# Query projected with features on partitions, its DMA transpose dropped, keys kept block-diagonal

## The chip, the cores and the metric

The kernel runs on one core of one Trainium2 chip. The metric is the device time of one execution in microseconds (us). Three runs of the kernel before gave 718.05, 722.68 and 723.33 us; the median is 722.68 us.

## The reference, cut to what matters

x has shape (8, 1024, 512), the context (8, 64, 512): eight batches, 64 keys each, 16 heads of 32 features, and 8192 rows of x, which the kernel treats as 64 tiles of 128 rows, eight to a batch. All arithmetic is in f32.

```python
q = layernorm(x) @ Wq.T + bq          # 512 x 512
k = ctx @ Wk.T + bk
v = ctx @ Wv.T + bv
scores = einsum('bqhd,bkhd->bhqk', q, k) / sqrt(32)   # 16 heads
out = einsum('bhqk,bkhd->bqhd', softmax(scores), v)
x = x + out @ Wo.T + bo
x = x + real(ifft(fft(layernorm(x)) @ w)) + bias      # folded to one 512 x 512 product
```

## The kernel before

To come near f32 with f16 products, each operand is split into a high f16 part (ScalarE) and a low one, the rest (VectorE or GpSimd), and a product is made in three passes: high by high, high by low, low by high (PASSES). Activations are turned for TensorE by DMA transposes, which SyncE issues.

Every engine runs its own in-order program. A loop step k holds work on different tiles, given by a list of (lag, stage): stage works on tile k minus lag. Steps 8 to 55 are a hardware loop of six rounds of eight steps on every engine (`steps`, line 233, called on line 1297 for TensorE), the others are written out.

TensorE's step (line 1261) is scores of tile k-1, queries of tile k+2, values of k-3, projection of k-5, the folded FFN product of k-7 (forward). SyncE's step (line 397) is: load rows (every second step, for two tiles), store rows (every second step), turn_o, turn_n1, turn_q, turn_n2, turn_p. VectorE's (line 1012) starts with the statistics of tile k+7, which waits for the rows just loaded, then result (adds the FFN product to the rows), maximum and shift of the scores of k-1, and so on. ScalarE's (line 741) has the exponentials, the norms and the high parts; GpSimd's (line 552) has the low parts of n1, n2 and q, both additions of bias rows and the small arithmetic of the standard deviations.

The query's way: `queries` multiplies n1T (stationary, 128 features by 128 rows) by WqT (moving, 512 columns), 12 matmuls into ps_q with rows on partitions; `take_q` (line 941) scales it and adds bq, `q_high` and `q_rest` write q_parts with the high and low part of each head side by side (32 + 32 features), `turn_q` turns that, so that 64 partitions hold high and low of one head. `scores` then makes 32 matmuls of 64 partitions by 64 columns: for each pair of heads, one with key_stack's first kind (high keys under both parts) and one with its second kind (low keys under the high part, zeros elsewhere), for each half of the partitions.

The keys' way in the setup: ScalarE and VectorE split the 128x2048 keys into kv_parts (which lies in ffn), `stack_keys` (line 333) moves them by eight DMAs into key_stack, and ScalarE copies the 64 keys of the current batch into batch_keys every four tiles (`place_keys`, line 729). SyncE issues `stack_keys` ahead of `place_middle` (line 327), two DMAs of one row each, for which GpSimd's `fold_columns` (line 473) waits in the making of the FFN matrix; `spectrum` on TensorE waits for what GpSimd makes of it.

Of the kernel before, what the change touches and what calls it, by code (L numbers as in the profile page):

```python
# [27 lines left out]
P = 128  # L28
# [38 lines left out]
def xattn_ffn_kernel(nc, x, ctx, Wq, bq, Wk, bk, Wv, bv, Wo, bo, w_halves, w_middle, w_edge, bias, cos_sin, identity, out):  # L67
# [22 lines left out]
    with stack:  # L90
# [16 lines left out]
        bq_rows = sb("bq_rows", [P, D], F32)  # L107
        bo_rows = sb("bo_rows", [P, D], F32)
        bias_rows = sb("bias_rows", [P, D], F32)
        ident = sb("ident", [P, P], F32)  # L110
        bk_cols = sb("bk_cols", [P, C], F32)
        peaks = sb("peaks", [P, 3, 8], F32)
# [20 lines left out]
        q_parts = sb("q_parts", [P, 2, PAIRS, 2, 2, HD], F16)  # L133
        qT = sb("qT", [P, 2, PAIRS, P], F16)
# [17 lines left out]
        with nc.sbuf_tensor("mirror", [P, 2, 2, D], F32) as mirror:  # L152
# [47 lines left out]
        kv_hi, kv_lo, keys_spread, values_spread = map(sem, ("kv_hi", "kv_lo", "keys_spread", "values_spread"))  # L200
        filled, ones_set, ffn_hi, ffn_lo = map(sem, ("filled", "ones_set", "ffn_hi", "ffn_lo"))
# [4 lines left out]
        keys_placed = sem("keys_placed")  # L206
# [9 lines left out]
        n1_turned, q_turned, p_turned, o_turned, n2_turned = (  # L216
            [sem(f"{name}_{turn}") for turn in range(2)]
            for name in ("n1_turned", "q_turned", "p_turned", "o_turned", "n2_turned"))
# [76 lines left out]
        def _(sp):  # L295
# [8 lines left out]
            sp.dma_start(bq_rows[:], bq.partition_broadcast(P)).then_inc(bq_in, 16)  # L304
# [27 lines left out]

            def stack_keys():

                sp.wait_ge(filled, 3)
                sp.wait_ge(kv_lo, 1)
                for h in range(HPC):
                    first = 2 * HD * (h % 2)
                    sp.dma_start(key_stack[first:first + HD, :, h // 2::2],
                                 kv_parts[HD * h:HD * h + HD]).then_inc(keys_spread, 16)  # L340
                    sp.dma_start(key_stack[first + HD:first + 2 * HD, 0, h // 2::2],
                                 kv_parts[HD * h:HD * h + HD, HIGH]).then_inc(keys_spread, 16)

            def turn_q(b, t):

                due(sp, (q_lo, at(b, t) + 1),
                    (s_made, at(b, t) - 1), alone=True)
                sp.dma_start_transpose(qT[:, t % 2], q_parts[:, t % 2].rearrange("p g u a d -> p (g u a d)")).then_inc(q_turned[t % 2], 16)  # L348
# [998 lines left out]
```

## Time and profile before

| | |
|---|---|
| median of the runs shown | 722.68 us |
| the profiled execution, its own time | 718.84 us |
| its span | 717.0 us |
| granted TensorE clock, mean | 0.983 |
| TensorE busy | 646.3 us (90%) |
| VectorE busy | 624.7 us (87%) |
| GpSimd busy | 591.3 us (82%) |
| ScalarE busy | 423.1 us (59%) |

The profiled execution takes 1.84 us more than its span, and lies 3.84 us below the median. Times below are microseconds from the span's start. In a timeline a row is a run of like instructions of one engine: its start, how long it lasted, the engine, the line, the operation, output and inputs, the count, and in brackets how long the engine was idle before it and for what. PE is TensorE, PEld its weight loads, SPq the queue of SyncE, DVE VectorE, ACT ScalarE, POOL GpSimd. The start of the first matmul of a stage against the start of the next stage is the time that a stage takes on TensorE; the duration in the row is longer, since matmuls are pipelined.

### The profile page before, as it was taken

The numbers are of one execution on the slowest core, as the hardware profiler recorded it, in microseconds if no ns is written. First come the engines' busy times: TensorE is split into PE (matmuls) and PEld (weight loads), VectorE is DVE, ScalarE is ACT, GpSimd is POOL, SyncE is SP. The second block draws the span as 40 slices with busy tenths as digits, with TensorE's granted clock in tenths as the row PEclk, the third lists the DMA queues.
The fourth block names the chain that finished last, engine by engine and source line by source line (L and its number), as shares of the span: only waits on it lengthen the run. The fifth ranks groups of instructions, "written<-read, shape, count | busy, mean of one in ns | idle before, by whom it ended". The sixth has DMA issues, their size and how long they took to land.

```text
span 717.0 us, 18244 instructions
## 1 busy us (share of the span) xinstructions
PE 646.3 (90%) x6108; PEld 336.5 (47%) x6108; DVE 624.7 (87%) x914; ACT 423.1 (59%) x562; POOL 591.3 (82%) x661
## 2 busy tenths in 40 slices
PE   2875777798989999999999999999999999999896
PEld 2652564344445444444444444444444444445442
DVE  3676799989888999998989898999898998999964
ACT  3534775667565766665666666566766755655631
POOL 3787885898887988899998999998999999886543
PEclk8998899999999999999999999999999999999999
DMA  8674577999999999999999999999999999999984
GB/s 317 232 201 90 96 144 138 183 205 220 219 192 222 222 223 223 214 207 221 221 221 214 221 220 215 212 218 224 223 220 219 217 213 216 179 212 177 200 160 132
DMA packets 418599, 145.26 MB, mean 203 GB/s; under 512 B 405123, under 2 KB 406787, under 8 KB 418309
## 3 DMA queue, kind: packets, MB, share of 16 engines
q1 hardware_dynamic: 418564, 144.83, 97.2%
q8 instruction: 19, 0.31, 0.2%
q14 instruction: 16, 0.12, 0.1%
HBM read 25.77 MB, written 16.78 MB: 59 GB/s over the span
## 4 chain that ended last, share of the span: by engine, by line
SPq 27%; DVE 19%; PE 15%; issue 14%; DMA 13%; POOL 8%; ACT 3%; DVEq 1%; POOLq 0%; ACTq 0%
DMA rows<-in_x_dram 8%; SPq L394 6%; PE ps_ffn L1257 5%; SPq L387 5%; SPq L380 4%; SPq L348 4%; DMA n2T<-n_parts 4%; PE ps_q L1221 4%; SPq L354 4%; PE ps_proj L1246 4%; DVE most L953 3%; DVE o_parts L815 3%; POOL n_parts L453 3%; DVE rows L938 1%; DVE prob_parts L989 1%
## 5 line engine op out<-in xcount | busy, mean ns | idle before, releaser
L1257 PE MATMUL ps_ffn<-ffn,n2T 128*128 128x512 f16 x732 | 168.5, 380 | 22.3 <-DMA n2T<-n_parts 21.5
L1221 PE MATMUL ps_q<-WqT,n1T 128*128 128x512 f16 x768 | 178.7, 383 | 4.9 <-DVE WqT L851 2.9
L453 POOL TENSOR_TENSOR n_parts<-n,n_parts 128x512 f16<-128x512 f32 x125 | 152.4, 1237 | 32.0 <-ACT n_parts L600 32.0
L709 ACT ACTIVATE prob<-shifted,factors 128x1024 f32<-128x1024 f32 x64 | 73.5, 1148 | 176.0 <-DVE shifted L959 176.0
L1246 PE MATMUL ps_proj<-WoT,oT 128*128 128x512 f16 x744 | 170.7, 379 | 4.7 <-DMA oT<-o_parts 4.7
L1257 PEld LDWEIGHTS ps_ffn<-ffn,n2T 128*128 128x128 f16 x732 | 67.2, 98 | 122.2 <-DMA n2T<-n_parts 35.7
L532 POOL TENSOR_TENSOR rows<-rows,bias_rows 128x512 f32 (+1 forms) x64 | 115.3, 1802 | 0.0
L1221 PEld LDWEIGHTS ps_q<-WqT,n1T 128*128 128x128 f16 x768 | 70.4, 98 | 86.2 <-issue 5.3
L1246 PEld LDWEIGHTS ps_proj<-WoT,oT 128*128 128x128 f16 x744 | 68.4, 98 | 78.7 <-DMA oT<-o_parts 5.2
L989 DVE SCALAR_TENSOR_TENSOR prob_parts<-prob,prob_parts 128x1024 f16<-128x1024 f32 x64 | 95.3, 1489 | 5.8 <-ACT prob_parts L715 5.8
L453 POOL TENSOR_TENSOR q_parts<-q_sum,q_parts 128x512 f16<-128x512 f32 x64 | 86.4, 1350 | 0.0
L544 POOL TENSOR_TENSOR rows<-rows,bo_rows 128x512 f32 (+1 forms) x64 | 85.6, 1338 | 0.3
L600 ACT ACTIVATE n_parts<-n 128x512 f16<-128x512 f32 x128 | 79.7, 623 | 2.7
L959 DVE TENSOR_TENSOR shifted<-ps_s,most 128x1024 f32<-128x1024 f32 x64 | 78.4, 1224 | 2.7
L953 DVE TENSOR_REDUCE most<-ps_s 128x16 f32<-128x1024 f32 x64 | 77.6, 1213 | 0.0
L965 DVE BATCH_NORM_STATS2 stats<-rows 128x6 f32 (+1 forms) x64 | 44.2, 691 | 37.6 <-DMA rows<-in_x_dram 34.5
L683 ACT ACTIVATE n<-rows,minus_mean,rstd 128x512 f32 (+1 forms) x64 | 51.6, 806 | 40.4 <-POOL minus_mean L525 40.4
L715 ACT ACTIVATE prob_parts<-prob 128x1024 f16<-128x1024 f32 x64 | 67.6, 1057 | 3.1
L815 DVE TENSOR_TENSOR o_parts<-o_rows,o_parts 128x512 f16<-128x512 f32 x64 | 62.5, 976 | 1.4 <-ACT o_parts L600 1.4
L1234 PEld LDWEIGHTS ps_o<-value_blocks,probT 128*128 128x128 f16 x1536 | 55.0, 97 | 14.5
L691 ACT ACTIVATE n<-rows,minus_mean,rstd 128x512 f32 (+1 forms) x64 | 51.2, 800 | 11.8 <-POOL minus_mean L506 11.8
L1234 PE MATMUL ps_o<-value_blocks,probT 128*128 (+2 forms) x1536 | 57.0, 193 | 0.0
(128 smaller groups left out, 799.0 us busy)
## 6 DMA issues: line engine op xcount, KB each, us to landing
rows<-in_x_dram SPq DMA_DIRECT2D x32, 512.0 KB, 4.1
out_dram<-rows SPq DMA_DIRECT2D x31, 512.0 KB, 3.5
ctx_raw<-in_ctx_dram SPq DMA_DIRECT2D x1, 1024.0 KB, 5.4
weight_raw<-in_Wk_dram SPq DMA_DIRECT2D x1, 1024.0 KB, 7.9
ffn<-in_Wq_dram SPq DMA_DIRECT2D x1, 1024.0 KB, 10.1
ahead<-in_w_halves_dram SPq DMA_DIRECT2D x1, 1024.0 KB, 14.0
mirror<-in_w_halves_dram SPq DMA_DIRECT2D x1, 1024.0 KB, 15.9
weight_raw<-in_Wv_dram SPq DMA_DIRECT2D x1, 1024.0 KB, 11.3
```

The costliest lines, as they stand in the source:

```text
L453: return pool.tensor_tensor(to, whole, high, ALU.subtract)
L532: pool.tensor_tensor(row, row, bias_rows[:], ALU.add).then_inc(x2b_made, 1)
L544: pool.tensor_tensor(row, row, bo_rows[:], ALU.add).then_inc(xb_made, 1)
L600: return act.activation(to, whole, ACT.Copy)
L815: return dve.tensor_tensor(to, whole, high, ALU.subtract)
L953: dve.tensor_reduce(most[:, t % 2], scores, AX.X, ALU.max).then_inc(s_max, 1)
L959: dve.tensor_tensor(shifted[:], scores, most[:, t % 2].unsqueeze(2).to_broadcast([P, HEADS, KEYS]), ALU.subtract).then_inc(s_shifted, 1)
L989: dve.scalar_tensor_tensor(out=prob_parts[:, t % 2, LOW], in0=prob[:], scalar=2.0 ** P_GAIN, in1=prob_parts[:, t % 2, HIGH], op0=ALU.mult, ...
L1221: last = pe.matmul(ps_q[:], n1T[:, t % 2, left, c], WqT[:, right, c], start=(c == 0 and i == 0), stop=(c == C - 1 and i == 2))
L1234: last = pe.matmul(ps_o[:, g, :width], probT[:, t % 2, left, g], value_blocks[:, right, b + t // TPB, g, :width], start=(i == 0), stop=(i ...
L1246: last = pe.matmul(proj_bank(b, t)[:], oT[:, t % 2, left, c], WoT[:, right, c], start=(c == 0 and i == 0), stop=(c == C - 1 and i == 2))
L1257: last = pe.matmul(ffn_bank(b, t)[:], n2T[:, t % 2, left, c], ffn[:, right, c], start=(c == 0 and i == 0), stop=(c == C - 1 and i == 2))
```

## The change

The query is now produced with features on partitions: WqT is the stationary operand (128 by 128) and n1T the moving one (128 columns), 48 matmuls in place of 12 with the same sums. Its high and low part are written straight into qT, and `turn_q` with its DMA transpose is gone. bq becomes a column per 128 features. Each 128-feature block holds four heads; a mask with a one for the even or the odd head of each 64 partitions makes block-diagonal keys (`keys_high` on ScalarE, `keys_rest` on VectorE, two instructions of 256 elements per partition each per batch, and a copy of 1024 elements four tiles later), so that 64 partitions hold two heads and 128 columns hold the 64 keys of the one and of the other. `scores` makes 24 matmuls of 64 partitions by 128 columns, three passes each. `stack_keys` and its eight DMAs are gone, as is the clearing of key_stack. TensorE's steps 8 to 55 are written out; the other engines keep their loops. `q_high` now waits for the scores of the tile two before it in place of a transpose.

```diff
@@ buffers
-        key_stack = sb("key_stack", [P, 2, PAIRS, B * KEYS], F16)
-        batch_keys = sb("batch_keys", [P, 2, 2, PAIRS, KEYS], F16)
+        key_cols = sb("key_cols", [P, C, B * KEYS], F32)
+        batch_keys = sb("batch_keys", [P, 2, 2, C, HPC // 2, KEYS], F16)
-        q_parts = sb("q_parts", [P, 2, PAIRS, 2, 2, HD], F16)
-        qT = sb("qT", [P, 2, PAIRS, P], F16)
+        qT = sb("qT", [P, 2, 2, C, P], F16)
@@ SyncE
-            step = staged((-8, load), (8, store), (4, turn_o), (-4, turn_n1), (-1, turn_q), (6, turn_n2),
+            step = staged((-8, load), (8, store), (4, turn_o), (-4, turn_n1), (6, turn_n2),
...
-            stack_keys()
@@ GpSimd
+            pool.memset(head_mask[:], 0.0).then_inc(filled, 1)
             pool.wait_ge(filled, 3)
+            for h in range(HPC):
+                pool.memset(head_mask[HD * h:HD * h + HD, h % 2:h % 2 + 1], 1.0).then_inc(mask_set, 1)
...
+                rest(qT[:, t % 2, LOW].rearrange("p c n -> p (c n)"), q_sum[:, t % 2],
+                     qT[:, t % 2, HIGH].rearrange("p c n -> p (c n)")).then_inc(q_lo, 1)
@@ ScalarE
-            def keys_high():
-                act.wait_ge(wq_lo, 1)
-                split(kv_parts, wide[:], PK, k_gain, kv_hi)
+            def keys_high(b, t):
...
+                due(act, (s_made, at(b, t) - 4))
+                for u in range(HPC // 2):
+                    act.activation(batch_keys[:, 0, HIGH, :, u], key_batches[:, :, b + t // TPB], ACT.Identity,
+                                   bias=0.0, scale=key_gains[:, u:u + 1]).then_inc(keys_hi, 1)
+
+            def copy_keys(b, t):
...
+                due(act, (keys_lo, 2 * b + 2))
+                act.activation(batch_keys[:, 1], batch_keys[:, 0], ACT.Copy).then_inc(keys_copied, 1)
...
                 due(act, (q_kept, at(b, t) + 1))
-                due(act, (q_turned[t % 2], rounds(b, t) * 16))
-                high(q_parts[:, t % 2, :, :, HIGH].rearrange("p g u d -> p (g u) d"),
-                     q_sum[:, t % 2].rearrange("p (h d) -> p h d", d=HD)).then_inc(q_hi, 1)
+                due(act, (s_made, at(b, t) - 1))
+                high(qT[:, t % 2, HIGH].rearrange("p c n -> p (c n)"), q_sum[:, t % 2]).then_inc(q_hi, 1)
@@ VectorE
+            def keys_rest(b, t):
+
+                for u in range(HPC // 2):
+                    due(dve, (keys_hi, 2 * (b + t // TPB) + u + 1))
+                    dve.scalar_tensor_tensor(out=batch_keys[:, 0, LOW, :, u], in0=key_batches[:, :, b + t // TPB],
+                                             scalar=key_gains[:, u:u + 1], in1=batch_keys[:, 0, HIGH, :, u],
+                                             op0=ALU.mult, op1=ALU.subtract).then_inc(keys_lo, 1)
...
-            split_rest(0, kv_parts[:, LOW], wide[:], kv_parts[:, HIGH], PK, kv_hi, kv_lo)
+            keys_rest(0, 0)
@@ TensorE
-                due(pe, (q_turned[t % 2], rounds(b, t) * 16 + 16))
+                due(pe, (q_lo, at(b, t) + 1))
                 due(pe, (s_shifted, at(b, t)))
...
-                for g in range(PAIRS):
-                    for kind in range(2):
+                for c in range(C):
+                    for i, (left, right) in enumerate(PASSES):
                         for half in range(2):
...
+                            last = pe.matmul(ps_s[:, half, P * c:P * c + P].rearrange("p (u n) -> p u n", n=KEYS),
+                                             qT[of_pair, t % 2, left, c], batch_keys[of_pair, t // 4 % 2, right, c],
+                                             start=(i == 0), stop=(i == 2))
...
-                for c in range(C):
-                    for i, (left, right) in enumerate(PASSES):
-                        last = pe.matmul(ps_q[:], n1T[:, t % 2, left, c], WqT[:, right, c],
-                                         start=(c == 0 and i == 0), stop=(c == C - 1 and i == 2))
+                for j in range(C):
+                    for c in range(C):
+                        for i, (left, right) in enumerate(PASSES):
+                            last = pe.matmul(ps_q[:, P * j:P * j + P], WqT[:, left, c, P * j:P * j + P], n1T[:, t % 2, right, c],
+                                             start=(c == 0 and i == 0), stop=(c == C - 1 and i == 2))
...
-            steps(pe, step, TPB)
-            step(0, TILES)
+            for k in range(TPB, TILES + 1):
+                step(0, k)
```

SyncE in the setup, from the transpose of the third tile's n1 to the two DMAs into mirror (`place_middle`); L339 and L341 are `stack_keys`. Before:

```order
L380 DMA_TRANSPOSE n1T<-n_parts 128x8x128 [waits q_made,n1_lo]
L339 DMA key_stack<-ffn 32x8x512 [waits kv_lo,filled]
L341 DMA key_stack<-ffn 32x4x512
L339 DMA key_stack<-ffn 32x8x512
L341 DMA key_stack<-ffn 32x4x512
L339 DMA key_stack<-ffn 32x8x512
L341 DMA key_stack<-ffn 32x4x512
L339 DMA key_stack<-ffn 32x8x512
L341 DMA key_stack<-ffn 32x4x512
L380 DMA_TRANSPOSE n1T<-n_parts 128x8x128 [waits q_made,n1_lo]
L348 DMA_TRANSPOSE qT<-q_parts 128x8x128 [waits q_lo]
L331 DMA mirror<-in_w_middle_dram 1x512 [waits minus_made]
```

The same stretch with the change (L332 is `place_middle`):

```order
L364 DMA_TRANSPOSE n1T<-n_parts 128x8x128 [waits q_made,n1_lo] x2
L332 DMA mirror<-in_w_middle_dram 1x512 [waits minus_made]
L332 DMA mirror<-in_w_middle_dram 1x512
L358 DMA rows<-in_x_dram 128x1024 [waits turn_made]
L364 DMA_TRANSPOSE n1T<-n_parts 128x8x128 [waits q_made,n1_lo] x2
```

The eight key DMAs and the query's transpose no longer stand between n1 and the two DMAs into mirror.

TensorE at the start of step 8, where its loop began; ISA and REGISTER_ALU are the loop's address and wait arithmetic. Before (scores, queries, the first values):

```order
L237 UNCONDITIONAL_BRANCH
L237 ISA
L231 ISA [waits q_turned_1]
L1209 MATMUL ps_s<-batch_keys,qT 128x64 [waits s_shifted]
L1209 MATMUL ps_s<-batch_keys,qT 128x64 x31
L231 ISA
L231 REGISTER_ALU [waits n1_turned_0]
L1221 MATMUL ps_q<-WqT,n1T 128x512 [waits q_kept]
L1221 MATMUL ps_q<-WqT,n1T 128x512 x11
L231 ISA
L231 REGISTER_ALU [waits p_turned_1]
L1234 ISA [waits o_kept]
```

With the change:

```order
L1220 MATMUL ps_s<-batch_keys,qT 128x128 [waits s_shifted,q_lo]
L1220 MATMUL ps_s<-batch_keys,qT 128x128 x23
L1233 MATMUL ps_q<-n1T,WqT 128x128 [waits q_kept,n1_turned_0]
L1233 MATMUL ps_q<-n1T,WqT 128x128 x47
L1246 MATMUL ps_o<-value_blocks,probT 128x66 [waits o_kept,p_turned_1]
L1246 MATMUL ps_o<-value_blocks,probT 128x64
```

Scores wait for GpSimd's q_lo in place of the transpose, 32 narrow matmuls have become 24 wider ones, 12 wide ones 48 narrow ones, and the arithmetic between them is gone.

## Rows read from the trace of the kernel before

**Rows 1.** Timeline of TensorE, one step inside the loop that waits for nothing

```profile
255.91 0.64 PE L1209 MATMUL ps_s<-batch_keys,qT 64*128 64x64 f16 x32
256.48 2.76 PE L1221 MATMUL ps_q<-WqT,n1T 128*128 128x512 f16 x12
259.08 0.89 PE L1234 MATMUL ps_o<-value_blocks,probT 128*128 x24
259.81 2.75 PE L1246 MATMUL ps_proj<-WoT,oT 128*128 128x512 f16 x12
262.56 2.76 PE L1257 MATMUL ps_ffn<-ffn,n2T 128*128 128x512 f16 x12
265.25 0.64 PE L1209 MATMUL ps_s<-batch_keys,qT 64*128 64x64 f16 x32
```

**Rows 2.** Timeline of TensorE, one step behind the loop that waits for nothing

```profile
650.35 0.64 PE L1209 MATMUL ps_s<-batch_keys,qT 64*128 64x64 f16 x32
650.93 2.76 PE L1221 MATMUL ps_q<-WqT,n1T 128*128 128x512 f16 x12
653.53 0.89 PE L1234 MATMUL ps_o<-value_blocks,probT 128*128 128x66 f16 x24
654.25 2.75 PE L1246 MATMUL ps_proj<-WoT,oT 128*128 128x512 f16 x12
656.84 2.75 PE L1257 MATMUL ps_ffn<-ffn,n2T 128*128 128x512 f16 x12
659.53 0.64 PE L1209 MATMUL ps_s<-batch_keys,qT 64*128 64x64 f16 x32
```

**Rows 3.** Timeline of TensorE, scores of tiles 7 and 59, first and last of 53

```profile
137.86 0.64 PE L1209 MATMUL ps_s<-batch_keys,qT 64*128 64x64 f16 x32
...
641.17 0.64 PE L1209 MATMUL ps_s<-batch_keys,qT 64*128 64x64 f16 x32
```

**Rows 4.** Waits of TensorE, 138 to 641 us: engine, line, releaser, us, times, longest

```profile
PE ps_ffn L1257 <- DMA n2T<-n_parts: 16.6, 34, 2.2
```

**Rows 5.** Timeline of SyncE's queue, one step and the next one's start

```profile
254.94 1.31 SPq L387 DMA_TRANSPOSE oT<-o_parts  x1
256.44 1.26 SPq L380 DMA_TRANSPOSE n1T<-n_parts  x1
257.80 1.27 SPq L348 DMA_TRANSPOSE qT<-q_parts  x1
259.17 1.31 SPq L354 DMA_TRANSPOSE n2T<-n_parts  x1
260.58 1.87 SPq L394 DMA_TRANSPOSE probT<-prob_parts  x1
262.84 0.71 SPq L374 DMA_DIRECT2D rows<-in_x_dram  x1
263.67 1.23 SPq L387 DMA_TRANSPOSE oT<-o_parts  x1
```

**Rows 6.** Waits of SyncE's queue, GpSimd and VectorE, 230 to 540 us

```profile
SPq L231 <- DVE o_parts L815: 7.0, 9, 1.0
SPq L231 <- POOL n_parts L453: 3.6, 11, 0.6
...
POOL minus_mean L506 <- POOL rstd L504: 6.0, 32, 0.3
POOL n_parts L453 <- ACT n_parts L600: 4.0, 8, 0.8
POOL vareps L518 <- DVE moments L969: 2.9, 2, 1.5
...
DVE stats L965 <- DMA rows<-in_x_dram: 17.8, 15, 2.2
```

**Rows 7.** Instruction queues of the page: packets, MB, share of 16 engines

```profile
q8 instruction: 19, 0.31, 0.2%
```

**Rows 8.** Costliest groups of the page: TensorE's weight loads for queries

```profile
L1221 PEld LDWEIGHTS ps_q<-WqT,n1T 128*128 128x128 f16 x768 | 70.4, 98 | 86.2 <-issue 5.3
```

**Rows 9.** Timeline of SyncE's queue and of GpSimd in the setup

```profile
44.33 0.77 SPq L339 DMA_DIRECT2D key_stack<-ffn  x1
...
53.45 1.76 SPq L348 DMA_TRANSPOSE qT<-q_parts  x1
55.26 0.75 SPq L331 DMA_DIRECT2D mirror<-in_w_middle_dram  x2
...
57.80 1.26 POOL L479 TENSOR_TENSOR ahead<-plus 128x512 f32<-128x512 f32 x1 [6.26 <-DMA mirror<-in_w_middle_dram]
...
65.16 1.16 POOL L453 TENSOR_TENSOR n_parts<-n,n_parts 128x512 f16<-128x512 f32 x1
```

**Rows 10.** Timeline of ScalarE and VectorE in the setup

```profile
39.77 2.00 ACT L601 ACTIVATE ffn<-wide,gains 128x2048 f16<-128x2048 f32 x1 [3.26 <-DVE gains L845]
...
41.81 2.44 DVE L851 SCALAR_TENSOR_TENSOR ffn<-wide,gains,ffn 128x2048 f16<-128x2048 f32 x1 [2.01 <-ACT ffn L601]
```

More of the change, by code:

```diff
@@ L331, in place_middle @@
                     sp.dma_start(mirror[0:1, which, 0], w_middle[1 - which:2 - which]).then_inc(middle_in, 16)
[L333 to L348, printed above, removed]
             def turn_n2(b, t):
@@ L547, in q_rest @@
                 due(pool, (q_hi, at(b, t) + 1), alone=True)
-                parts_of = q_parts[:, t % 2].rearrange("p g u a d -> p a (g u) d")
-                rest(parts_of[:, LOW], q_sum[:, t % 2].rearrange("p (h d) -> p h d", d=HD),
-                     parts_of[:, HIGH]).then_inc(q_lo, 1)
+                rest(qT[:, t % 2, LOW].rearrange("p c n -> p (c n)"), q_sum[:, t % 2],
+                     qT[:, t % 2, HIGH].rearrange("p c n -> p (c n)")).then_inc(q_lo, 1)
             step = staged((7, n2_rest), (-4, n1_rest), (6, deviation2), (-2, add_bo), (-1, q_rest), (7, add_bias),
@@ L653, in projection_weight_high, with place_keys, values_high @@
                 split(WoT, weight_raw[:], PO, o_gain, wo_hi)
-            def keys_high():
+            key_batches = key_cols[:].rearrange("p c (b n) -> p c b n", n=KEYS)
+            def keys_high(b, t):
+                if t == 0 and isinstance(b, int):
+                    act.wait_ge(k_gain, 1)
+                due(act, (s_made, at(b, t) - 4))
[3 more added lines that the diff above has]
+            def copy_keys(b, t):
+                due(act, (s_made, at(b, t) - 4))
+                due(act, (keys_lo, 2 * b + 2))
+                act.activation(batch_keys[:, 1], batch_keys[:, 0], ACT.Copy).then_inc(keys_copied, 1)
+            def place_keys(b, t):
+                if t % TPB == 0 and not (t == 0 and isinstance(b, int)):
+                    keys_high(b, t)
+                if t % TPB == 4:
+                    copy_keys(b, t)
+            def values_high():
                 act.wait_ge(wq_lo, 1)
-                split(kv_parts, wide[:], PK, k_gain, kv_hi)
-            def values_high():
-                act.wait_ge(keys_spread, 2 * HPC * 16)
-                split(kv_parts, wide[:], PV, v_gain, kv_hi)
+                split(kv_parts, wide[:], PV, v_gain, v_hi)
             def spread_high():
                 act.wait_ge(ones_set, 2)
-                act.wait_ge(kv_hi, 2)
+                act.wait_ge(v_hi, 1)
                 for b in range(2):
@@ L1010, in moments2, with next_keys @@
                 dve.bn_aggr(moments[:, 1, t % TPB], stats[:, 1, t % 2]).then_inc(x2_moments, 1)
+            key_batches = key_cols[:].rearrange("p c (b n) -> p c b n", n=KEYS)
+            def keys_rest(b, t):
[4 more added lines that the diff above has]
+                                             op0=ALU.mult, op1=ALU.subtract).then_inc(keys_lo, 1)
+            def next_keys(b, t):
+                if t % TPB == 0 and not (t == 0 and isinstance(b, int)):
+                    keys_rest(b, t)
             step = staged((-7, stat1), (8, result), (1, maximum), (1, shift), (3, reciprocals), (-2, take_q),
-                          (3, take_o), (4, o_rest), (5, residual), (-7, moments1), (1, p_rest), (5, stat2),
+                          (3, take_o), (4, o_rest), (5, residual), (-1, next_keys), (-7, moments1), (1, p_rest), (5, stat2),
                           (5, moments2))
```

65 lines of the change are left out of this document (30 added, 35 removed).

## The prediction

> **What bounds it now.** I read the timeline of TensorE first, because its busy share is the highest. A step that waits for nothing takes 9.34 us inside the loop, from one scores to the next [rows 1], and 9.18 us behind it [rows 2]. The parts are the same but for one: from the projection's first matmul to the FFN product's it is 2.75 us in the loop and 2.59 us behind it, so the loop costs 0.16 us a step there. The real pace is slower than either: 52 steps from tile 7 to tile 59 take 503.31 us [rows 3], 9.68 us each. The waits of TensorE show why: 16.6 us in that stretch go to n2T, the last transpose before the FFN product [rows 4]. 52 x 9.18 + 48 looped steps x 0.16 + 16.6 = 501.6 us, so the stretch is explained within 2 us.
>
> Why is n2T late? In SyncE's queue five transposes and, every second step, a load or a store follow each other almost without a hole: 8.73 us for the step shown, of which qT has 1.37 (257.80 to 259.17) [rows 5]. In 310 us this queue waits 10.6 us in all [rows 6]; that is 0.33 us a step of 9.6. Behind it the load of x is issued late, and VectorE stands 17.8 us (0.55 a step) before the statistics of those rows [rows 6]; VectorE's maximum, ScalarE's exponentials and second norm, GpSimd's low part and then n2T follow from there. So SyncE's queue and TensorE share the bound, some 9.3 us each, and GpSimd is close behind: of its waits only 6.9 us are for other engines (4.0 and 2.9) [rows 6], so it needs about 9.6 - 0.2 = 9.4 us.
>
> **The change, steady stretch, on TensorE.** Two unit prices. Twelve matmuls of 512 columns take 2.59 us, 215.8 ns each; 24 values matmuls, each with its own 128x128 weights and 64 or 66 columns (65.3 on average), take 0.72 to 0.73 us, 30.2 ns each [rows 1, 2]. The line through both is 0.4155 ns a column, and gives 56.2 ns at 128 columns. *Queries*: 48 x 56.2 = 2.70 us where it was 2.60: +0.10. Its bounds are columns alone (215.8 / 4 = 54.0 ns, -0.01 us) and a weight load that nothing hides (98 ns, [rows 8], +2.1 us). I take the line, since the values matmuls already load full weights every 30 ns, so a load fits beneath 56.
>
> *Scores*: 32 matmuls in 0.575 us are 18 ns each [rows 1, 2], less than their 64 columns, so the two halves of the partitions run together; a pair costs 35.9 ns, 5.7 more than a values matmul. A pair of 128 columns is then 35.9 + 64 x 0.4155 = 62.5 ns, and 12 pairs 0.75 us: +0.17. Bounds: columns alone, 12 x 54.0 = 0.65 (+0.07), and halves one after the other, 24 x 56.2 = 1.35 (+0.78). I take the pair, whose overlap the rows show.
>
> *Written-out steps*: -0.16 in 48 steps. A TensorE step thus needs 9.18 + 0.10 + 0.17 = 9.45 us: 0.11 more than in the loop now, 0.23 less than the pace now.
>
> The price of writing out is the instruction stream. One queue carried 19 packets and 0.31 MB [rows 7], 16 KB a packet. If it is TensorE's, its program before (25 written tiles of 184 matmuls and loads, some 400 more in the setup) is 62 bytes an instruction; 64 tiles of 240 are then 0.95 MB, a packet every 11 us. Tiles behind the loop already stream so, and [rows 2] show no hole. Cost taken: 0; cover gone, it would be a hole on TensorE per packet, bounded by the 2.2 us of the longest wait [rows 4].
>
> **The other engines.** SyncE loses 1.37 us a step and needs about 7.9 (9.3 - 1.4): no bound any more. The loads go out earlier, so VectorE's 0.55 us hole closes; VectorE needs 9.6 - 0.55 = 9.05, plus two keys_rest of 256 elements per eight tiles (an eighth of [rows 10]'s 2.44, 0.3 each, with overhead 0.4): +0.1. GpSimd's q_rest keeps its size, 0. ScalarE trades two copies of the keys per batch for two short instructions and one copy: 0, it waits for the shifted scores anyway. q_high's new wait, the scores of two tiles before, is met about when it issues; behind it stands the next tile's first norm, with time to spare: 0. Scores now wait for q_lo, made two steps earlier: 0.
>
> So TensorE at 9.45 and GpSimd at 9.4 bound the pace together. Such a pair will not mesh perfectly. I leave a fifth of the n2T waits (3.3 us, 0.07 a step): 9.52 x 52 = 495.0 us. Term: 503.3 - 495.0 = **-8.3 us** (bounds -11.9 with no wait left, 0 with the pace unchanged).
>
> **Setup.** SyncE issues the key DMAs from 44.33 and the query's transpose at 53.45; the two DMAs into mirror go out at 55.26, and GpSimd stands 6.26 us for them until 57.80 [rows 9]. Without the nine issues they need only n1 of tile 3. Splitting the keys falls from 2.00 + 2.44 us to about 0.8 + 0.8, 2.8 us less ahead of the statistics that follow [rows 10]. The fold can begin up to 7 us earlier; but GpSimd's next low part (65.16, [rows 9]) waits for ScalarE behind TensorE's value products and queries, which move by some 2 us plus GpSimd's own hole. I take **-4 us** (bounds 0 and -7). The clearing of key_stack lay in idle time: 0. **Tail** (from tile 59): three steps with +0.27 on TensorE, three transposes fewer: 0.
>
> **Sum.** 718.84 - 8.3 - 4.0 = 706.5 us for an execution like the profiled one. That one lies 3.84 us below the median of three; I add half of it and say **708 us**.
>
> **A page that speaks against it.** [Rows 1, 2] show 215.8 ns for 512 columns and 30.2 ns for about 65 with a load each. The Trainium skill, "TensorE: Matmul & The Clock Gate", section "Back-to-back issue gap", holds that in a stream of loads and matmuls the sustained spacing is set by both, about 81 ns at 128 columns and about 131 at 512. By that figure queries would take 3.89 us and scores about 1.0, an estimate of some 780 us in all. The rows differ from it at 512 columns, and the loads of the values matmuls came every 30 ns.
>
> **Rivals.**
> 1. *GpSimd or the mesh of the loops holds the pace* (9.6 to 9.7). For: GpSimd's 9.4, and SyncE's order makes every engine wait for every other. Against: TensorE steps of 9.34 follow each other now whenever n2T is there [rows 1]. Then only the setup is gained: 718.84 - 4 + 2 = 717 us. Chance 0.22.
> 2. *The halves of scores do not overlap* with three passes over 128 columns: 1.35 us, TensorE's step 9.18 + 0.10 + 0.78 = 10.06, so 52 x 10.06 = 523.1, +19.8; with setup and half the gap 718.84 + 19.8 - 4 + 2 = 737 us. It decides slower from the point where the step passes 9.76 (9.68 + 4/52), that is where a pair costs 88 ns rather than 62.5. For: a pair now costs more than one. Against: 18 ns a matmul. Chance 0.12, with smaller causes on TensorE such as a thin instruction stream.
> 3. *A load with new weights is not hidden beneath 128 columns.* In the worst case of the rows 98 ns each: queries 4.70, scores 1.18, step 9.18 + 2.10 + 0.60 = 11.88, 52 steps 618 us, some 831 us in all. This is the page's rule as a mechanism. Against: the values rows. Chance 0.04.
> 4. *All waits vanish and the whole 7 us of setup are gained*: 718.84 - 11.9 - 7 + 2 = 702 us. Chance 0.12.
>
> Forecast, 701 to 714: 0.50.
>
> **Numbers.** A change of under 1% (7.2 us) can hardly be told from none: faster is under 715.5, slower over 729.9. The forecast and rival 4 are faster, and a little of rival 1 (0.04): 0.64 together with a discount of 0.02. Rival 1's rest and the slow edge of the forecast: 0.19. Rivals 2 and 3: 0.17. The range of 8 in 10 is 699 to 724; it leaves out rivals 2 and 3 and the fringe.
>
> **What would show it.** Queries on TensorE from first matmul to the values': 2.70 us; scores to queries: 0.75; projection to FFN 2.59 everywhere. Scores to scores 9.45 to 9.55 in the middle, TensorE's wait for n2T under 5 us. SyncE's queue with holes of over 1 us a step; VectorE without the wait for rows. GpSimd's fold before 53 us. It would be wrong if scores take over 1 us, if loads on TensorE stand between matmuls, or if GpSimd is busy without a hole while TensorE waits.

## The result: slower by about 1%

The changed kernel takes 729.65 us (723.63 to 732.41, 11 runs), the one before 721.03 us on the same chips (718.05 to 723.33, 11 runs). The ratio is 1.011, 95% interval 1.0083 to 1.0138: slower, where 708 us were forecast. The profiled span grew from 717.0 to 723.3 us at the same granted clock (0.983 and 0.981). The profiled executions took 718.84 and 725.09 us, 2.2 and 4.6 us below these medians: the traces show 6.3 us of a difference of 8.6, and the other 2.3 us stand in no trace.

Three stretches of TensorE's timeline add up to these 6.3 us. Scores of tile 7 start at 138.08 (137.86 before, [rows 3]): +0.2 where -4 was forecast. From there to tile 59, 646.58, it is 508.50 us (503.31 before): +5.2 where -8.3 was forecast, 9.78 us a step. From tile 59 to the end it is +0.9, forecast 0.

First the step that was forecast. Timeline of TensorE in the changed kernel (start, us, engine, line, operation, tiles, count), beside [rows 1]:

```profile
256.65 0.84 PE L1220 MATMUL ps_s<-batch_keys,qT 64*128 64x128 f16 x24
257.43 2.85 PE L1233 MATMUL ps_q<-n1T,WqT 128*128 128x128 f16 x48
260.12 0.89 PE L1246 MATMUL ps_o<-value_blocks,probT 128*128 128x66 f16 x24
260.85 2.75 PE L1258 MATMUL ps_proj<-WoT,oT 128*128 128x512 f16 x12
263.44 2.75 PE L1269 MATMUL ps_ffn<-ffn,n2T 128*128 128x512 f16 x12
266.12 0.84 PE L1220 MATMUL ps_s<-batch_keys,qT 64*128 64x128 f16 x24
```

Scores to queries 0.78 us, queries to values 2.69, projection to FFN 2.59, the whole 9.47: TensorE's part is as forecast (0.75, 2.70, 2.59, 9.45). But 52 such steps are 492.4 us, and the stretch took 16.1 more. Here is the end of one of the long steps, 381.37 to 392.74 us, and the page's waits over the whole span (engine, tile and line, releaser: us, times, longest):

```profile
385.57 2.75 PE L1258 MATMUL ps_proj<-WoT,oT 128*128 128x512 f16 x12
390.05 2.76 PE L1269 MATMUL ps_ffn<-ffn,n2T 128*128 128x512 f16 x12 [1.73 <-DMA n2T<-n_parts]
392.74 0.84 PE L1220 MATMUL ps_s<-batch_keys,qT 64*128 64x128 f16 x24
```

```profile
ACT qT L585 <- PE ps_s L1220: 44.3, 36, 5.7
POOL n_parts L439 <- ACT n_parts L585: 28.1, 17, 5.6
...
PE ps_ffn L1269 <- DMA n2T<-n_parts: 17.7, 14, 3.6
```

The first is the new wait of q_high, which the sum priced at nothing. The last is the same wait as in [rows 4], which was to vanish. The waits of SyncE's queue say that this queue is no bound any more: it now waits where in [rows 6] it had no time to.

```profile
SPq L232 <- POOL n_parts L439: 44.4, 38, 2.2
SPq L232 <- DVE o_parts L806: 28.7, 19, 3.7
```

**What makes that step long.** The longest steps end at the scores of tiles 17, 25, 33, 49 and 57 (11.6, 10.7, 11.4, 11.3 and 10.9 us; a batch has eight tiles), behind the instructions that make a batch's keys. The step to tile 41 is no such step (9.60), and the one to tile 37, with no key instruction ahead of it, took 10.64. Timeline of VectorE, then of GpSimd, then of SyncE's queue, ahead of the wait at 390.05:

```profile
370.69 2.13 DVE L1012 SCALAR_TENSOR_TENSOR batch_keys<-key_cols,key_gains,batch_keys 128x256 f16<-128x256 f16 x2
372.74 0.17 DVE L963 BATCH_NORM_AGGREGATE moments<-stats 128x2 f32<-128x6 f32 x1
372.83 2.09 DVE L983 SCALAR_TENSOR_TENSOR prob_parts<-prob,prob_parts 128x1024 f16<-128x1024 f32 x1
374.84 0.68 DVE L1000 BATCH_NORM_STATS2 stats<-rows 128x6 f32 x1
...
382.64 0.17 DVE L963 BATCH_NORM_AGGREGATE moments<-stats 128x2 f32<-128x6 f32 x1
382.73 1.19 DVE L983 SCALAR_TENSOR_TENSOR prob_parts<-prob,prob_parts 128x1024 f16<-128x1024 f32 x1
```

```profile
372.50 3.44 POOL L439 TENSOR_TENSOR n_parts<-n,n_parts 128x512 f16<-128x512 f32 x2
...
382.98 1.00 POOL L504 TENSOR_SCALAR vareps<-moments 128x2 f32<-128x2 f32 x1 [1.98 <-DVE moments L963]
...
385.44 2.27 POOL L439 TENSOR_TENSOR n_parts<-n,n_parts 128x512 f16<-128x512 f32 x2
```

```profile
386.67 1.23 SPq L338 DMA_TRANSPOSE n2T<-n_parts  x1
```

The two keys_rest take 2.13 us and p_rest (the low part of the probabilities, `prob_parts`) behind them 2.09, where the next tile's takes 1.19; GpSimd's two low parts beside it take 3.44 us, where 2.27 follow. VectorE is late by the time of the next step's statistics (moments at 382.64), GpSimd stands 1.98 us for them, its low parts then free the transpose n2T at 386.67, and TensorE gets it at 390.05. Without the key instructions (experiment 2) p_rest takes 1.43 us at this place and the low parts 2.27, and the step is 9.47 instead of 11.37. The steps to tiles 25, 49 and 57 lose their length there too, but those to tiles 17 and 37 keep it (10.98 and 10.69): they are not the keys' doing, and experiment 10 comes back to them. Over 310 us eight such instructions cost 1045 ns each, not the 0.4 us of the sum (groups of that stretch by form: busy, mean ns | idle before):

```profile
L1012 DVE SCALAR_TENSOR_TENSOR batch_keys<-key_cols,key_gains,batch_keys 128x256 f16<-128x256 f16 x8 | 8.0, 1045 | 0.0
```

**What became of the setup.** The fold did begin earlier: the DMAs into mirror are issued at 48.34 (55.26 before, [rows 9]), and scores of tile 1 start at 73.35 instead of 79.83. At tile 2 (87.05 against 87.25) the gain is gone. Timeline of ScalarE, VectorE, TensorE and GpSimd there:

```profile
74.30 0.63 ACT L585 ACTIVATE qT<-q_sum 128x512 f16<-128x512 f32 x1 [5.70 <-PE ps_s L1220]
74.83 1.99 ACT L586 ACTIVATE ffn<-wide,gains 128x2048 f16<-128x2048 f32 x1
76.86 2.35 DVE L842 SCALAR_TENSOR_TENSOR ffn<-wide,gains,ffn 128x2048 f16<-128x2048 f32 x1 [7.11 <-ACT ffn L586]
...
82.47 0.79 PE L1176 MATMUL ps_proj<-trig,fold_high 128*128 128x256 f32 x2 [5.49 <-DVE sums L871]
...
83.16 2.51 POOL L439 TENSOR_TENSOR turned<-sums,turned 128x512 fp32r<-128x512 f32 x2 [10.04 <-ACT turned L585]
```

ScalarE holds tile 3's query back until scores of tile 1 are through, because qT has two buffers and the same one is still read; the values' high part stands behind it in ScalarE's order, VectorE waits 7.11 us for that, and TensorE 5.49 and GpSimd 10.04 for what VectorE and ScalarE do next. The clock takes the last microsecond: the spectrum's second product begins 1.05 us earlier than before (82.47 against 83.52), but after TensorE's 5.49 us of idling its granted clock is 0.50 from 82.40 to 85.80, that is the level of 1.2 GHz, where the kernel before has 1.00 (2.4 GHz) from 83.50 to 87.20.

So the first theories were: **K**, the keys' instructions on VectorE; **Q**, q_high's new wait; and, as a rival to both, **S**, the written-out instruction stream. The page of the changed kernel has it at 63 packets where [rows 7] had 19:

```profile
q8 instruction: 63, 1.03, 0.6%
```

### The profile page after: what moved, and what is told of

Read it like the earlier page. It is cut to its first block, busy times and chain, and to the rows that moved or that the text cites. A ratio compares the mean times of both kernels' runs of the same rounds, so it can differ in the third digit from the quotient of the medians.

```text
span 723.3 us, 21449 instructions
## 1 busy us (share of the span) xinstructions
PE 662.7 (92%) x7900; PEld 447.8 (62%) x7900; DVE 636.8 (88%) x929; ACT 425.1 (59%) x569; POOL 587.8 (81%) x665
## 3 DMA queue, kind: packets, MB, share of 16 engines
q8 instruction: 63, 1.03, 0.6%
## 4 chain that ended last, share of the span: by engine, by line
DVE 29%; PE 22%; issue 18%; DMA 10%; POOL 9%; SPq 6%; ACT 3%; DVEq 2%; POOLq 0%; ACTq 0%
DMA rows<-in_x_dram 6%; PE ps_q L1233 6%; PE ps_ffn L1269 5%; DVE most L947 5%; PE ps_proj L1258 4%; POOL n_parts L439 3%; DMA n2T<-n_parts 3%; DVE prob_parts L983 3%; DVE stats L1000 3%; DVE rows L995 3%; DVE rows L930 3%; SPq L378 3%; DVE o_parts L806 2%; DVE o_rows L975 2%; PE ps_s L1220 2%
## 5 line engine op out<-in xcount | busy, mean ns | idle before, releaser
L1233 PE MATMUL ps_q<-n1T,WqT 128*128 128x128 f16 x3072 | 184.5, 220 | 1.8 <-DVE WqT L842 1.8
L439 POOL TENSOR_TENSOR n_parts<-n,n_parts 128x512 f16<-128x512 f32 x125 | 157.7, 1279 | 28.1 <-ACT n_parts L585 28.1
L1233 PEld LDWEIGHTS ps_q<-n1T,WqT 128*128 128x128 f16 x3072 | 173.6, 98 | 9.2 <-DVE WqT L842 2.2
L518 POOL TENSOR_TENSOR rows<-rows,bias_rows 128x512 f32 (+1 forms) x64 | 108.3, 1693 | 0.0
L983 DVE SCALAR_TENSOR_TENSOR prob_parts<-prob,prob_parts 128x1024 f16<-128x1024 f32 x64 | 98.3, 1537 | 4.1 <-ACT prob_parts L720 4.1
L439 POOL TENSOR_TENSOR qT<-q_sum,qT 128x512 f16<-128x512 f32 x64 | 87.3, 1364 | 0.0
L530 POOL TENSOR_TENSOR rows<-rows,bo_rows 128x512 f32 (+1 forms) x64 | 81.6, 1275 | 0.3
L585 ACT ACTIVATE qT<-q_sum 128x512 f16<-128x512 f32 x64 | 40.1, 626 | 48.0 <-PE ps_s L1220 44.3
L1220 PEld LDWEIGHTS ps_s<-batch_keys,qT 64*128 64x128 f16 x1536 | 43.6, 95 | 29.0 <-issue 26.9
L806 DVE TENSOR_TENSOR o_parts<-o_rows,o_parts 128x512 f16<-128x512 f32 x64 | 57.8, 904 | 1.4 <-ACT o_parts L585 1.4
L696 ACT ACTIVATE n<-rows,minus_mean,rstd 128x512 f32 (+1 forms) x64 | 51.2, 800 | 11.6 <-POOL minus_mean L492 11.6
## 6 DMA issues: line engine op xcount, KB each, us to landing
weight_raw<-in_Wv_dram SPq DMA_DIRECT2D x1, 1024.0 KB, 10.7
```

Source lines behind the costliest of these rows:

```text
L439: return pool.tensor_tensor(to, whole, high, ALU.subtract)
L518: pool.tensor_tensor(row, row, bias_rows[:], ALU.add).then_inc(x2b_made, 1)
L530: pool.tensor_tensor(row, row, bo_rows[:], ALU.add).then_inc(xb_made, 1)
L585: return act.activation(to, whole, ACT.Copy)
L806: return dve.tensor_tensor(to, whole, high, ALU.subtract)
L983: dve.scalar_tensor_tensor(out=prob_parts[:, t % 2, LOW], in0=prob[:], scalar=2.0 ** P_GAIN, in1=prob_parts[:, t % 2, HIGH], op0=ALU.mult, ...
```

## Experiments

Ratios are to the kernel before, run on the same chip; "pace" is the mean step from tile 7 to tile 59 in the profiled execution (9.679 before, 9.779 with the change).

**1. Q alone.** Four buffers for the query:

```diff
-        qT = sb("qT", [P, 2, 2, C, P], F16)
+        qT = sb("qT", [P, 4, 2, C, P], F16)
-                due(act, (s_made, at(b, t) - 1))
+                due(act, (s_made, at(b, t) - 3))
```

> The changed kernel with qT in four buffers instead of two, so that ScalarE's high part of the query waits for the scores of four tiles before and no longer of two. Theory A (the changed kernel lost its gain at two places: ScalarE's high part of the query now stands behind scores, 5.7 us at one place of the setup and 44 us of idle in all, and VectorE's parts of the keys are dear): the setup gains 4 to 6 us (scores of tile 2 at 81 to 83 us, where the changed kernel has 87.05), ScalarE's wait for the scores ahead of qT falls from 44.3 us to under 5; the pace behind it gains at most 2 us, since ScalarE waits for the shifted scores there anyway; ratio to the kernel before 1.002 to 1.006. Theory B (TensorE's step, 9.47 us instead of 9.34, is all of the loss, and SyncE's queue was never the bound): no change, 1.011.

Measured 1.0028 (1.0008 to 1.0048). ScalarE's wait is gone, and scores of tile 7 start at 133.42: 4.7 us earlier than with two buffers, and 4.4 earlier than in the kernel before, which is the term of -4 us. The new wait thus cost 0.8%, and the traces show its cost in the setup only. The pace is no better (9.816, 1.9 us more over the stretch), but the step to tile 17 alone is 2.1 us longer than with two buffers (13.68 against 11.56): there the clock fell after a wait of 2.35 us, and the FFN product took 4.45 us where 2.75 are usual (granted clock 0.61 from 228.8 to 233.2):

```profile
228.83 4.45 PE L1269 MATMUL ps_ffn<-ffn,n2T 128*128 128x512 f16 x12 [2.35 <-DMA n2T<-n_parts]
```

**2, 3. K without and with Q.** Keys of batch 0 for all tiles; keys_high, copy and keys_rest of the other batches are left out:

```diff
             def next_keys(b, t):
-                if t % TPB == 0 and not (t == 0 and isinstance(b, int)):
-                    keys_rest(b, t)
+                return
```

> The changed kernel with the keys of batch 0 used for all batches: the high and low parts and the copies for batches 1 to 7 on ScalarE and VectorE are left out (the output is then that of other keys). Theory A: VectorE loses seven stretches of 1.9 to 2.7 us and the slowed instructions beside them, and the long step at each batch's start (10.7 to 11.6 us in the changed kernel) falls to about 10, what the loop's end alone costs before; 7 x 1.3 = 9 us less, ratio to the kernel before 0.997 to 1.001. Theory B: the keys lie beside other work, under 2 us, 1.009 to 1.011.

Measured 0.9991 (0.9969 to 1.0013), pace 9.611.

> Both edits together: four buffers of qT, and the parts of the keys for batches 1 to 7 left out. Theory A: the gains add, 13 to 16 us under the changed kernel, ratio to the kernel before 0.988 to 0.993, scores to scores 9.5 to 9.6 us on the mean of tiles 7 to 59. This would be what the prediction had forecast (0.982). Theory B: 1.009 to 1.011.

Measured 0.9911 (0.9878 to 0.9943), 713.5 us, pace 9.618, theory A in all three. Taking the keys' work away is worth 1.2% with either number of buffers, and K and Q together more than the whole loss. In keys_once TensorE's wait for n2T between 138 and 640 us is 4.0 us (11.4 with the change). This row shows only the wait of the first matmul. What the engine loses is seen better from the start of the projection to the start of the FFN product: over the 52 steps that exceeds 2.59 us a step by 7.2 us in keys_once and by 15.2 with the change, and the difference of 8.0 us is nearly all of the 8.7 us by which the stretch is shorter.

**4. The whole computation, keys made in the setup.** Four buffers; both parts of all batches' block-diagonal keys are made once, by instructions of 2048 elements:

```diff
+            def keys_rest():
+                for u in range(HPC // 2):
+                    dve.wait_ge(keys_hi, u + 1)
+                    dve.scalar_tensor_tensor(out=all_keys[:, LOW, u].rearrange("p c n -> p (c n)"), ...
```

> A kernel with the right output: four buffers of qT, and the block-diagonal keys of all eight batches made once in the setup (two instructions of 2048 elements on ScalarE and two on VectorE), read by TensorE without a copy per batch. Theory A: the pace of q_four_keys_once (9.5 to 9.6 us a step); the setup pays 3 to 5 us for the larger key instructions (2 x 2.0 and 2 x 2.4 us in place of 0.9 and 2.2) and may hide some of it; ratio to the kernel before 0.992 to 0.999. Theory B: 1.011 or more.

Measured 0.9986 (0.997 to 1.0001). The pace is 9.571, but scores of tile 7 start at 139.98, 6.6 us later than in experiment 1: the work is taken from a place without slack and put in another.

**5. The whole computation, keys masked by ScalarE.** Four buffers; the keys are split once in the setup, and per batch ScalarE multiplies both parts by the heads' 0/1 mask, so VectorE has no keys_rest:

```diff
+                for u in range(HPC // 2):
+                    act.activation(batch_keys[:, 0, :, :, u], key_batches[:, :, :, b + t // TPB], ACT.Identity,
+                                   bias=0.0, scale=head_mask[:, u:u + 1]).then_inc(keys_placed, 1)
```

> A kernel with the right output: four buffers of qT; the keys are split in the setup as in the kernel before (2048 elements on ScalarE and on VectorE), and per batch ScalarE alone multiplies both parts by the head mask (two instructions of 512 elements) and copies them for the second half, so that VectorE has no key work in the loop. Theory A: the pace of q_four_keys_once (9.6 us) at about 1 us more in the setup: 714 us, ratio to the kernel before 0.989 to 0.995, faster than both kernels. If instead any key work per batch costs the long step, whoever does it: 1.000 to 1.003, as q_four_buffers.

Measured 711.85 us, 0.9907 (0.988 to 0.9933): faster than both kernels. Groups of 230 to 540 us by form, and TensorE's waits of 140 to 640 us:

```profile
L650 ACT ACTIVATE batch_keys<-key_parts,head_mask 128x512 f16 x8 | 5.3, 706 | 0.0
```

```profile
PE ps_ffn L1257 <- DMA n2T<-n_parts: 3.2, 6, 1.4
```

The same job of twice the elements takes 706 ns on ScalarE, which has the time, and the waits for n2T shrink from 11.4 us to 3.2. Experiments 2 and 3 took key work from ScalarE too; this one gives ScalarE more and gains as much, so it is VectorE's part that cost.

**6. S in the kernel before.** TensorE's steps written out, nothing else:

```diff
-            steps(pe, step, TPB)
-            step(0, TILES)
+            for k in range(TPB, TILES + 1):
+                step(0, k)
```

> The kernel before with TensorE's steps 8 to 55 written out and nothing else. Theory A (SyncE's queue holds the pace before, TensorE is let go by n2T): TensorE's own step falls from 9.34 to 9.18 us, but the wait for n2T takes it up; ratio 0.997 to 1.001. Theory B (TensorE's own step bounds the kernel before): 48 x 0.16 = 7.7 us less, 0.989. Theory C (the longer instruction stream costs time): 1.002 or more.

Measured 1.0282 (1.0251 to 1.0314), pace 10.042: the largest effect of all, on the side of theory C. The page, and waits of 138 to 640 us:

```profile
q8 instruction: 49, 0.80, 0.4%
```

```profile
POOL n_parts L453 <- ACT n_parts L600: 48.1, 23, 3.6
DVE stats L965 <- DMA rows<-in_x_dram: 47.1, 23, 3.5
PE ps_ffn L1257 <- DMA n2T<-n_parts: 28.6, 35, 2.0
```

TensorE has no holes of its own: its shortest steps are 9.18 us, and what it waits for is n2T (16.6 before, [rows 4]) and, for 5.0 us, oT (0.2 before). What is later is SyncE's queue, where the mean issue of n1T grew from 1.62 to 1.76 us, of qT from 1.32 to 1.48 and of probT from 2.07 to 2.21 between 140 and 640 us; between 230 and 540 oT landed 4.8 us after its issue instead of 4.4, n1T 4.2 instead of 3.7. Thirty packets more came with a span 19.3 us longer, 0.64 us a packet. That writing out costs this much is shown; that it does so through the fetching of instructions is the likeliest reading, and no run parts it from a loop's other effects on the order of events.

**7. The change with the loop put back** (the reverse edit in the changed kernel):

> The changed kernel with TensorE's steps 8 to 55 in the loop again. Theory A: most steps of the changed kernel are TensorE's own 9.47 us, so nearly all of 48 x 0.16 = 7.7 us comes back, less what the long steps at each batch's start hide: 4 to 8 us over the changed kernel, ratio to the kernel before 1.017 to 1.022. Theory C (the instruction stream costs time): faster than the changed kernel, under 1.009.

Measured 1.0315 (1.0282 to 1.0347), outside the ranges of both theories: the loop is worse here than writing out, and by more than its 0.16 us a step. TensorE at a round's edge, and the page:

```profile
220.12 0.85 PE L1220 MATMUL ps_s<-batch_keys,qT 64*128 64x128 f16 x24 [2.22 <-issue]
220.90 2.35 PE L1233 MATMUL ps_q<-n1T,WqT 128*128 128x128 f16 x39
224.30 0.66 PE L1233 MATMUL ps_q<-n1T,WqT 128*128 128x128 f16 x9 [1.05 <-issue]
224.80 2.17 PE L1246 MATMUL ps_o<-value_blocks,probT 128*128 x24
...
232.25 0.84 PE L1220 MATMUL ps_s<-batch_keys,qT 64*128 64x128 f16 x24
...
241.72 0.84 PE L1220 MATMUL ps_s<-batch_keys,qT 64*128 64x128 f16 x24
```

```profile
q8 instruction: 75, 1.23, 0.7%
```

The body is 1920 matmuls and loads; that it is fetched anew in every round follows from 75 packets, more than the 63 of the written-out program, and TensorE stands for it at the edges: steps of 11.0 to 13.6 us. The body of the kernel before, 1472, was fetched once (19 packets). Within a round a step is 9.47 us (232.25 to 241.72), the same as written out.

**8. SyncE relieved in the kernel before.** The query's transpose is left out from tile 2 on, so that the scores of later tiles read old queries:

```diff
             def turn_q(b, t):
+                if not isinstance(b, int) or at(b, t) > 1:
+                    return
```

> The kernel before with the query's DMA transpose issued for tiles 0 and 1 only; scores of all later tiles read those two tiles' qT and wait for the query's low part on GpSimd instead. Left out: the turning of the query from tile 2 on, so the output is wrong. Loop, matmuls and key DMAs stay as before. Theory A: SyncE's queue has 1.37 us a step to spare, the pace falls from 9.68 to 9.40 to 9.48 us (TensorE's 9.34 plus a rest), 10 to 14 us less: ratio 0.980 to 0.986. Theory B (SyncE's queue is not the bound): 0.997 or more.

Measured 0.9897 (0.9872 to 0.9923), pace 9.540, a smaller gain than theory A had. Waits of SyncE's queue and of GpSimd, 138 to 640 us:

```profile
SPq L231 <- POOL n_parts L455: 71.3, 47, 2.6
...
POOL n_parts L455 <- ACT n_parts L602: 2.2, 2, 1.7
```

The queue now waits for GpSimd, and GpSimd for nobody: by these waits it holds the pace at 9.54, as rival 1 had it (no run made GpSimd faster), and the transpose is worth 1.0%.

**9. The same, written out.**

> The kernel before without the query's transpose from tile 2 on (its output is not the reference's), and with TensorE's steps written out: before_no_q_transpose (0.990) plus the writing out. In the kernel before the writing out cost 0.028. Theory A (the stream costs the same whatever SyncE's queue holds, since TensorE or all transfers wait for it): 1.012 to 1.022. Theory B (it costs by making the transposes longer, and so only where SyncE's queue has no slack): 0.990 to 0.997, with GpSimd holding the pace as without the writing out.

Measured 0.998 (0.9959 to 1.0), pace 9.584, between the two theories and close to B. Writing out costs 0.8% here where it cost 2.8% in experiment 6. The pace suffers by 0.04 us a step instead of 0.36, so most of the cost hung on the query's transpose being there: on SyncE's full queue, or on the transfer itself, which this run does not tell apart. The rest lies ahead of tile 7 (139.86 against 136.42) and behind tile 59, and this execution's clock was lower (0.974 against 0.986).

**10, 11, 12. A loop short enough to stay.** TensorE's steps 8 to 55 in a loop of four steps, 960 matmuls and loads, first in the kernel of experiment 3, with the keys and values of batch 0:

```diff
-            for k in range(TPB, TILES + 1):
-                step(0, k)
+            with pe.Fori(2, 14) as h:
+                for k in range(4):
+                    step(h, k)
+            for k in range(TPB * (B - 1), TILES + 1):
+                step(0, k)
```

> The changed kernel with four buffers for the query, the keys and values of batch 0 used for all batches (so the output is not the reference's), and TensorE's steps 8 to 55 in a loop whose body is four steps (960 matmuls and loads) instead of written out. It is to be compared with q_four_keys_once, 0.991, whose steps are written out. Theory A (the written-out stream costs time here as in before_written_out): the instruction queue falls from 63 packets to 20 to 25, the long steps inside a batch go, and the pace falls from 9.62 towards TensorE's own 9.47, which is worth up to 0.15 x 52 = 7.8 us: ratio 0.980 to 0.988. Theory B (the stream is hidden once SyncE and VectorE have time to spare): ratio 0.989 to 0.994. Theory C (every round of a loop costs TensorE some 0.5 to 1 us, as at the edges in after_looped, whatever the body's size): twelve rounds, ratio 0.998 to 1.008.

Measured 0.9866 (0.9837 to 0.9896), pace 9.575. The page and TensorE's waits of 140 to 640 us:

```profile
q8 instruction: 21, 0.34, 0.2%
```

```profile
PE ps_ffn L1275 <- DMA n2T<-n_parts: 0.2, 1, 0.2
```

The matmuls' wait for n2T is 0.2 us instead of 4.0, but by the starts of projection and FFN product the gain is smaller: 5.7 us over 2.59 a step instead of 6.9. What goes are the two long steps that the keys did not explain: to tile 17 it is 9.53 us (10.33 in experiment 3) and to tile 37 it is 9.74 (10.23). Written out it was 0.9911; the intervals overlap by 0.002, and of the 4.5 us between the two profiled executions 2.1 lie behind tile 59, where both are written out. So the stream's price in the changed kernel, some 0.45%, is probable and not settled.

> A whole kernel: keys_masked_on_act (0.991) with TensorE's steps 8 to 55 in a loop of four steps; so that the body is the same in every round, a pair of tiles reads the first copy of the keys and the next pair the second one. Theory A (the written-out stream costs time): 0.980 to 0.988, with the instruction queue at 20 to 25 packets. Theory B (hidden): 0.988 to 0.994; the two copies of the keys are refreshed closer to their use, which may cost a little either way. Theory C (round edges cost): 0.996 to 1.008.

This is the whole kernel of experiment 5 with the short loop; its two copies of the keys now alternate every two tiles, so that a copy is made closer to its use. Measured 1.0031 (1.0013 to 1.005), in theory C's range, but not for its reason. TensorE waits for nothing between 140 and 640 us; it is slow itself:

```profile
323.17 1.46 PE L1243 MATMUL ps_o<-value_blocks,probT 128*128 x24
...
333.27 1.53 PE L1243 MATMUL ps_o<-value_blocks,probT 128*128 x24
```

Two in four values stages take 1.5 us instead of 0.89. Here the values' address comes from a division of the loop's counter. With linear addresses in two nested loops:

```diff
+            with pe.Fori(1, B - 1) as b:
+                with pe.Fori(0, 2) as g:
+                    for k in range(3, 7):
+                        step((b, g), k)
```

> A whole kernel: keys_masked_on_act (0.991) with TensorE's steps 11 to 58 in two nested loops, eight rounds' worth of batches outside and their two halves inside, so that the body is four steps and every address and wait is linear in the two counters, and the values of a body all belong to one batch. In half_batch_loop_masked_on_act the batch came from a division, and the values of two tiles in four took 1.46 and 1.53 us instead of 0.89, which made 1.003 of it. Theory A (that division was its whole loss, and the resident body takes away the stream's cost): the values take 0.89 everywhere, the steps are 9.5 to 9.8, the instruction queue carries 20 to 25 packets, ratio 0.983 to 0.989. Theory B (any address from a counter costs in a short body, or the refreshing of the keys closer to their use costs): the values or scores stay long, ratio 0.993 to 1.005. Theory C (the stream's cost is already hidden in keys_masked_on_act): 0.989 to 0.993, the same as there.

Measured 713.65 us, 0.9902 (0.9884 to 0.992), the same as experiment 5. TensorE again waits for nothing, three steps of four are 9.47 us, and the fourth is 10.2, since one values stage in four is still long:

```profile
319.43 1.49 PE L1243 MATMUL ps_o<-value_blocks,probT 128*128 x24
```

Theory A fell in that point; the ratio is theory C's and the long stage theory B's. That addresses from a counter are what costs there is likely, as with static addresses (experiment 10) the stage took 0.89, but which part of them was not tried.

## Why the prediction was wrong, step by step

- **TensorE's unit prices**: right. Queries 2.69 (2.70), scores 0.78 (0.75), so rivals 2 and 3 fell. The rule weighed against them, about 81 ns at 128 columns (the Trainium skill, "TensorE: Matmul & The Clock Gate", section "Back-to-back issue gap"), is not what this trace has: 48 matmuls with a load each in 2.69 us are 56.0 ns. The formula of the same section for a matmul by itself, columns / 2.4 + 2.5 ns, gives 55.8.
- **"The loop costs 0.16 us a step"**: wrong. With the loop kept, steps are 9.18 us in experiment 8 (231.91 to 241.09) and 9.47 in experiment 7, and the kernel before has one of 9.17 inside its loop (scores at 178.66 and 187.83). The 0.16 of [rows 1] against [rows 2] is n2T, a little late: in that very step the weight loads waited for it, though the matmuls' row shows no wait:

```profile
262.55 2.27 PEld L1257 LDWEIGHTS ps_ffn<-ffn,n2T 128*128 128x128 f16 x12 [0.49 <-DMA n2T<-n_parts]
```

From projection to FFN product the 52 steps before took 25.0 us over 2.59 each, and nearly every late FFN product began 3.3 to 3.6 us after n2T's issue, that is when it lands. The sum saw 16.6 of that as the wait and 7.7 as the loop, and so agreed within 2 us by luck, with a wrong split. Nothing was to be gained by writing out.

- **"Cost taken: 0" for the instruction stream**: wrong. [Rows 7] were read rightly (62 bytes an instruction, 0.95 MB forecast, 1.03 measured), and [rows 2] rightly showed no hole on TensorE; the price is paid elsewhere, 2.8% of the time in the kernel before. The loop could not have stayed as it was, though: experiment 7 is slower still. The Trainium skill, "Runtime: NRT & Kernel Launch", section "Instruction fetch mechanics", has TensorE's instruction memory hold 2048 instructions, refilled in blocks of 16 KiB; packets of 16 KB and a body of some 1500 (1472 matmuls and loads, and waits) fetched once agree with it. The body that was fetched each round, 1920 and waits, comes close to that figure. That crossing a block is "mostly hidden" does not agree with 1.028, if the packets are the cause.
- **VectorE, "+0.1" a step for keys_rest**: the term that was mis-sized most. It was scaled by size from [rows 10]; a pair took 2.14 us on average (seven pairs, 1.89 to 2.67) instead of 0.8, that is +0.27 a step, in one lump ahead of the statistics. A mean over eight steps hid that lump. Experiments 2 and 3 price it at 1.2%, some 8.7 us of the stretch (508.5 against 499.8). The sum held VectorE's 9.15 against TensorE's 9.45 and so let keys_rest cost nothing.
- **q_high's new wait, "0"**: wrong in the setup, right in the steady stretch. "Met about when it issues" was argued from the steady order; in the setup scores wait for the spectrum, and the wait grew to 5.70 us with the values' high part behind it. Experiment 1 prices it at 0.8%. "Behind it stands the next tile's first norm" named the steady queue alone.
- **Setup, "-4 us"**: the earlier fold came true (6.5 us at tile 1) and was lost to that wait, the last microsecond of it to the lower clock behind the wait. With four buffers the term was right (-4.4).
- **SyncE is no bound any more; a fifth of the n2T waits is left**: the first is right (44.4 and 28.7 us of waits in its queue), the second wrong: 11.4 of 16.6 us remained, now behind VectorE. "VectorE's hole before rows closes" closed by half: 16.4 us remain of 29.6 in 138 to 640 us.
- **GpSimd needs 9.4**: about 9.54 by the waits of experiment 8. It would have left the forecast of 9.52 without a margin even with keys for nothing.

The whole: the forecast of 706.5 us for an execution of 718.84 is 704.7 us of span, beside 717.0. +13.5 in the 52 steps (8.7 of it the keys), +4.2 in the setup and +0.9 in the tail make 723.3. Of the other 4.8 us in the steps 2.7 lie in the two long ones that the keys leave (to tiles 17 and 37 in experiment 2); the rest is not traced. The result lies above the range, whose upper end of 724 went little beyond rival 1, an unchanged pace; no rival let a new lump on VectorE or a wait in the setup take back more than was gained.

## What to carry to other kernels

Price a new instruction that comes once in eight steps as a lump where it stands, and follow what is behind it to the bound engine; its mean says little. Look for a new buffer's wait in the setup too, where the order of the engines differs from the steady one. Before a loop is written out, or its body made longer, count its instructions: in the kernel before, a body that was fetched once beat the written-out program by 2.8%; in the changed kernel a body fetched every round lost to the written-out program, and a short one fetched once came out even with it (experiments 5 and 12). And where a wait decides, look at the starts of the stages on both sides of it: the rows of waits show only a part.

## What the runs showed of the hardware that was not expected

- Writing TensorE's steps out cost time without a hole on TensorE other than its waits for transposes: 30 more packets of 16 KB with 19.3 us more, and SyncE's issues and landings some tenths of a us longer (experiment 6). How these hang together is not shown; without the query's transpose the pace loses 2.3 us over the stretch instead of 18.9 (experiment 9).
- A loop body of 1472 matmuls and loads came with 19 packets and so was fetched once, one of 1920 with 75 and so anew each round, with stops of up to 2.2 us (experiment 7).
- The same values stage of 24 matmuls takes 0.89 us or 1.46 to 1.53 in short loops whose addresses come from counters (experiments 11 and 12).
- VectorE's three-operand instruction of 256 elements takes 1.05 us on average in the run of the kernel, and one of 1024 elements 1.19 or 2.08 us at different times. GpSimd's two low parts take 2.28 us, but 3.43 at 294.47 beside the second. The keys need not be there for it: in keys_once, whose loop makes no keys, five of the six pairs of over 3 us (3.26 or 3.27) start 0.9 to 1.2 us behind the start of a p_rest of 1.99 to 2.26 us. The two seem to slow each other; no run took one of them away alone.
